# VO is fetched inside the attention stage, and two jobs of the shared expert are done ahead of the sorted blocks

## The diff under test

Three edits. The loads of VO from DRAM leave the end of the context stage and stand first on SyncE in attention; TensorE waits for them ahead of the output product of each turn's first block, and the per-head copy of VO and the semaphore of its store live on over both stages. In the expert stage `up(4)`, `up(5)` and their `silu` and `mix` go in front of the sorted blocks, and TensorE waits for `mix(5)` before the first of them.

```diff
--- before.py
+++ after.py
@@ -71,13 +71,13 @@
         cxT = sb("cxT", [P, KD, NB * S2])
         wqT = sb("wqT", [P, H // 2, D])
         kvT = sb("kvT", [P, H, NB * S2])
-        vo = sb("vo", [S2, NB, H, D])
+        vo = mem["vo_heads"]
         sd = sb("sd1", [P, TB])
         bank = [ctx.enter_context(nc.psum_tensor(f"cbank{i}", [P, HALF], F32)) for i in range(BANKS)]
         filled = sem("filled")
         act_emptied = sem("act_emptied")
         dve_emptied = sem("dve_emptied")
-        limits_done, stored, ld_vo = sem("limits_done"), sem("stored"), sem("ld_vo")
+        limits_done, stored = sem("limits_done"), mem["vo_stored"]
         sd_done, rs_done = sem("sd1_done"), sem("rs1_done")
 
         J_CTX, J_KV = 0, 1
@@ -109,15 +109,6 @@
                 emptied(sp, J_VO + (b + 1) * H // 2 - 1)
                 emptied(sp, J_VO + (b + 1) * H // 2 - 2)
                 sp.dma_start(mem["vo_dram"][b, :, :].rearrange("(h j) e -> j h e", j=S2), vo[:, b, :, :]).then_inc(stored, 16)
-            sp.wait_ge(stored, 16 * NB)
-            for b in range(NB):
-
-                vo_b, vo_to = mem["vo_dram"][b], mem["vo"][:, b]
-                sp.dma_start(vo_to[:, 0:HJ_CHUNKS - 1, :], vo_b[0:(HJ_CHUNKS - 1) * P, :].rearrange("(c p) e -> p c e", p=P)).then_inc(ld_vo, 16)
-                sp.dma_start(vo_to[0:HJ_LAST, HJ_CHUNKS - 1, :], vo_b[(HJ_CHUNKS - 1) * P:HJ, :]).then_inc(ld_vo, 16)
-
-                sp.dma_start(vo_to[HJ_LAST:HJ_LAST + 1, HJ_CHUNKS - 1, :], io["L0_xattn_bo"].unsqueeze(0)).then_inc(ld_vo, 16)
-            sp.wait_ge(ld_vo, 16 * 3 * NB)
 
         @block.tensor
         def _(pe):
@@ -973,6 +964,7 @@
         s_ps = [ctx.enter_context(nc.psum_tensor(f"s_ps{i}", [P, HALF], F32)) for i in range(SG)]
         pT_ps = [ctx.enter_context(nc.psum_tensor(f"pT_ps{i}", [P, 4, P], F32)) for i in range(2)]
         o_ps = [ctx.enter_context(nc.psum_tensor(f"o_ps{i}", [P, D], F32)) for i in range(2)]
+        ld_vo = sem("ld_vo")
         ld_experts, ones_set, warmed, zeroed = sem("ld_experts"), sem("ones_set"), sem("warmed_sqrt2"), sem("zeroed")
         x1_done = sem("x1_done")
         xT_full, xT_copied, scored = sem("xT_full"), sem("xT_copied"), sem("scored")
@@ -998,6 +990,14 @@
         @block.sync
         def _(sp):
 
+            sp.wait_ge(mem["vo_stored"], 16 * NB)
+            for b in range(NB):
+
+                vo_b, vo_to = mem["vo_dram"][b], mem["vo"][:, b]
+                sp.dma_start(vo_to[:, 0:HJ_CHUNKS - 1, :], vo_b[0:(HJ_CHUNKS - 1) * P, :].rearrange("(c p) e -> p c e", p=P)).then_inc(ld_vo, 16)
+                sp.dma_start(vo_to[0:HJ_LAST, HJ_CHUNKS - 1, :], vo_b[(HJ_CHUNKS - 1) * P:HJ, :]).then_inc(ld_vo, 16)
+
+                sp.dma_start(vo_to[HJ_LAST:HJ_LAST + 1, HJ_CHUNKS - 1, :], io["L0_xattn_bo"].unsqueeze(0)).then_inc(ld_vo, 16)
             sp.dma_start(mem["w_r"][:], io["L0_ffn_Wr"].rearrange("(k p) e -> p k e", p=P)).then_inc(ld_experts, 16)
             sp.dma_start(mem["bias"][:], io["L0_ffn_expert_bias"].unsqueeze(0).broadcast_to([P, E])).then_inc(ld_experts, 16)
             sp.dma_start(mem["rank"][:], io["c_rank"]).then_inc(ld_experts, 16)
@@ -1152,6 +1152,8 @@
             def outputs(turn, s):
                 n = turn * TURN + s
                 pe.wait_ge(added, n + 1)
+                if s == 0:
+                    pe.wait_ge(ld_vo, 16 * 3 * NB)
                 for c in range(HJ_CHUNKS):
                     w = P if c < HJ_CHUNKS - 1 else HJ_LAST + 1
                     if c % 4 == 0:
@@ -1341,7 +1343,7 @@
                 copy_x(c)
             for b in range(NB):
                 gate(b)
-            for q in range(2 * BPB):
+            for q in range(2 * BPB + 2):
                 silu(q)
             for s in range(-2, XJ - 1):
                 if s + 2 < XJ:
@@ -1349,7 +1351,7 @@
                 if s + 1 >= 0:
                     silu_slot(s + 1)
             deviations(0)
-            for q in range(2 * BPB, 2 * CH):
+            for q in range(2 * BPB + 2, 2 * CH):
                 silu(q)
             deviations(1)
             deviations(2)
@@ -1512,6 +1514,8 @@
             mix(3)
             add(2)
             add(3)
+            mix(4)
+            mix(5)
             COMBINE = {XB + 9 + 3 * i: 2 * i for i in range(BB // 2)}
             SECOND, MEASURE = ({s + by: n for s, n in COMBINE.items()} for by in (1, 2))
             for s in range(-1, XJ + 1):
@@ -1527,12 +1531,10 @@
                     combine_second(SECOND[s], SECOND[s] + 2)
                 if s in MEASURE:
                     measure(MEASURE[s], MEASURE[s] + 2)
-            mix(4)
             invert(0)
             normalize(0, 4)
-            mix(5)
+            mix(6)
             normalize(4, 8)
-            mix(6)
             combine(8, 10)
             add(4)
             measure(8, 10)
@@ -1584,7 +1586,7 @@
                 c, f = divmod(q, 2)
                 if q >= 2:
                     pe.wait_ge(mixed_s, q - 1)
-                if q == 2 * BPB:
+                if q == 2 * BPB + 2:
                     pe.wait_ge(xsT_copied, XJ)
                     pe.wait_ge(mixed_x, XJ)
                 for w, o in ((w_sg, g_ps), (w_su, u_ps)):
@@ -1655,7 +1657,10 @@
             down(0)
             up(3)
             down(1)
+            up(4)
+            up(5)
             pe.wait_ge(added, PAIRS // 2)
+            pe.wait_ge(mixed_s, 2 * BPB + 2)
             pe.wait_ge(table_done, NB)
             load_owner(0)
             for s in range(-2, XJ + 1):
@@ -1669,8 +1674,6 @@
                     turn_hid(s)
                 if s >= 1:
                     down_slot(s - 1)
-            up(4)
-            up(5)
             up(6)
             down(2)
             up(7)
@@ -1713,13 +1716,16 @@
         sb = lambda n, s, d=F32: ctx.enter_context(nc.sbuf_tensor(n, s, d))
         mem["G"] = sb("G", [P, NB, KD, HJ])
         mem["vo"] = sb("vo_in", [P, NB, HJ_CHUNKS, D])
+        mem["vo_stored"] = ctx.enter_context(nc.semaphore("vo_stored"))
         mem["upper"] = sb("upper", [P, NB * S2])
         mem["rs1"] = sb("rs1", [P, TB])
         for name, shape in (("w_gu", [P, KD, E, 2 * F]), ("w_sg", [P, KD, 2, F]), ("w_su", [P, KD, 2, F]), ("w_down", [P, FB, D]), ("w_r", [P, KD, E]), ("bias", [P, E]),
                             ("rank", [P, E]), ("before", [P, P]), ("steps", [P, E]), ("upto", [P, E, E]), ("order", [P, XB]), ("zero", [P, D])):
             mem[name] = sb(name, shape)
-        stage_context(nc, io, mem)
-        stage_attention(nc, io, mem)
+        with ExitStack() as folded:
+            mem["vo_heads"] = folded.enter_context(nc.sbuf_tensor("vo_heads", [S2, NB, H, D], F32))
+            stage_context(nc, io, mem)
+            stage_attention(nc, io, mem)
         stage_experts(nc, io, mem)
```

## The program it belongs to

```python
x = _layernorm(x + _L0_attn_ref(x, ...), axis=-1)               # the mixer, a scan over 1024 steps
x = _layernorm(x + _L0_xattn_ref(x, ctx_1024, mask_BxS2_bk1, Wq, Wkv, Wo, bo), axis=-1)
x = _layernorm(x + _L0_ffn_ref(x, Wr, Wg, Wu, Wd, Sg, Su, Sd, expert_bias), axis=-1)

# _L0_xattn_ref
q = x @ Wq
k, v = jnp.split(context @ Wkv, 2, axis=-1)
sim = jnp.einsum('bhid,bhjd->bhij', q, k) * SCALE               # 16 heads
sim = jnp.clip(jnp.where(mask[:, None, None, :], sim, max_neg), -5.0, 5.0)
out = jnp.einsum('bhij,bhjd->bhid', jax.nn.softmax(sim, axis=-1), v)
return out.transpose(0, 2, 1, 3).reshape(B, N, INNER) @ Wo + bo

# _L0_ffn_ref
logits = xf @ Wr + expert_bias
top_v, top_i = jax.lax.top_k(logits, 2)
rw = ...                                                        # softmax of the two, at their experts
h = jax.nn.silu(jnp.einsum('td,edf->tef', xf, Wg)) * jnp.einsum('td,edf->tef', xf, Wu)
out = jnp.einsum('te,ted->td', rw, jnp.einsum('tef,efd->ted', h, Wd))
out = out + jax.nn.silu(xf @ Sg) * (xf @ Su) @ Sd               # the shared expert
```

## Baseline

| what | us |
| --- | --- |
| median of 3 executions (lowest, highest) | 1777.39 (1775.70, 1781.89) |
| the profiled execution's own time | 1774.93 |
| its span | 1773.1 |
| context stage, from its first transpose to its last vector instruction | 1401.45 to 1430.29 |
| first output product of attention (L1159) starts | 1465.7 |
| expert stage, first instruction | 1610.84 |
| last indirect scatter of the first half, from its start to its landing | 2.40 |
| `up(4)` and `up(5)` on TensorE start | 1738.64 and 1742.08 |
| last vector instruction, a normalization, ends | 1770.57 |

### Profiler output for the unedited kernel

One profiled execution on the slowest core, in us unless ns is written; L12 is line 12 of the kernel. 1 busy time (PEld: TensorE's weight loads), 2 busy tenths in 40 slices (PEclk: granted clock), 3 DMA queues, 4 the chain that ended last, 5 costly groups with the idle time before them and its releaser, 6 DMA issues. The chain is left out here.

```text
span 1773.1 us, 34312 instructions
## 1 busy us (share of the span) xinstructions
PE 1625.6 (92%) x11556; PEld 1382.4 (78%) x11556; DVE 1495.4 (84%) x1234; ACT 1362.8 (77%) x2382; POOL 1313.7 (74%) x601
## 2 busy tenths in 40 slices
PE   7967999999999999999999998999999959998896
PEld 3424898888899888889888888988888837776684
DVE  7585999999999999999999999999998445554367
ACT  3556999999999999989999999999996033333242
POOL 0053899999999999999999999999999012221633
PEclk9978999999999999999999999999999979998999
DMA  8731555454544444444444454444444273000564
GB/s 300 211 7 58 164 149 146 141 149 137 188 135 137 149 146 140 148 161 137 145 147 143 143 168 139 137 149 143 142 148 152 101 229 114 0 1 6 174 207 125
DMA packets 204331, 244.51 MB, mean 138 GB/s; under 512 B 80211, under 2 KB 166447, under 8 KB 203967
## 3 DMA queue, kind: packets, MB, share of 16 engines
q1 hardware_dynamic: 184735, 217.86, 39.6%
q10 hardware_dynamic: 16416, 16.78, 2.8%
q0 software_dynamic: 3072, 8.39, 1.5%
HBM read 199.46 MB, written 42.50 MB: 136 GB/s over the span
## 5 line engine op out<-in xcount | busy, mean ns | idle before, releaser
L949 POOL TENSOR_TENSOR prod<-x,C_all 128x1024 f32<-128x1024 f32 x496 | 1174.1, 2413 | 31.0 <-DVE x L870 29.8
L870 DVE TENSOR_TENSOR_SCAN x<-decay,inp 128x1024 f32<-128x1024 f32 x512 | 1140.9, 2272 | 18.8 <-PE inp L784 9.5
L753 ACT ACTIVATE inT<-duT,B_now 128x256 f32<-128x256 f32 x1536 | 640.2, 497 | 22.8 <-PE inp L784 15.1
L793 PE MATMUL yT<-ident,prod 128*128 128x128 f32 x4096 | 550.4, 277 | 47.7 <-DVE duT L885 6.9
L759 ACT ACTIVATE decay<-delta,rates_now 128x1024 f32<-128x1024 f32 x512 | 557.8, 1137 | 2.6 <-DVE x L870 2.6
L793 PEld LDWEIGHTS yT<-ident,prod 128*128 128x128 f32 x4096 | 449.5, 141 | 106.3 <-POOL prod L949 96.4
L779 PE MATMUL inp<-ident,inT 128*128 128x128 f32 x3072 | 428.4, 276 | 19.0 <-ACT inT L753 10.1
L779 PEld LDWEIGHTS inp<-ident,inT 128*128 128x128 f32 x3072 | 346.7, 142 | 45.5 <-DVE x L870 24.5
L784 PE MATMUL inp<-B_diag,duT 128*128 128x128 f32 x2048 | 313.7, 276 | 0.8 <-DMA C_all<-C_dram 0.8
L784 PEld LDWEIGHTS inp<-B_diag,duT 128*128 128x128 f32 x2048 | 270.4, 192 | 1.2 <-DMA C_all<-C_dram 1.2
L1121 POOL TENSOR_TENSOR p<-p,den 128x1232 f32<-128x1232 f32 x16 | 36.0, 2250 | 120.0 <-DVE den L1085 120.0
(11 more groups left out here) (183 smaller groups left out, 1165.7 us busy)
## 6 DMA issues: line engine op xcount, KB each, us to landing
C_all<-C_dram SPq DMA_DIRECT2D x256, 512.0 KB, 3.8
B_diag<-diag_dram SPq DMA_DIRECT2D x256, 128.0 KB, 3.5
diag_dram<-duT ACTq DMA_DIRECT2D x2, 8192.0 KB, 26.3
xs_dram<-zero SPq DMA_DIRECT2D x2, 2944.0 KB, 17.5
eo_dram<-eo SPq DMA_DIRECT2D x46, 128.0 KB, 2.3
xs<-xs_dram SPq DMA_DIRECT2D x22, 256.0 KB, 3.3
sz_dram<-sz SPq DMA_DIRECT2D x8, 512.0 KB, 2.6
sz_q<-sz_dram SPq DMA_DIRECT2D x4, 1024.0 KB, 6.7
```

The source lines that it names most:

```text
L753: last = nc.scalar.activation(inT[n % N_T][:, c, :], chunks(quarter)[:, c, :], ACT.Identity, scale=B_now[s][:, c, col:col + 1])
L793: last = nc.tensor.matmul(yT[:, c, k * P:(k + 1) * P], prod[i % N_PROD][:, c * P:(c + 1) * P], mem["ident"][:], start=start and c % 2 == 0 ...
L870: nc.vector.tensor_tensor_scan(state[i % N_STATE][:], decay[i % N_DECAY][:], bank(at, i)[:], 0.0, ALU.mult, ALU.add).then_inc(scan_done, 1)
L949: nc.gpsimd.tensor_tensor(prod[i % N_PROD][:], state[i % N_STATE][:], C_all[n % N_C][:], ALU.mult).then_inc(prod_done, 1)
```

## Expected

Where the first edit acts, the prediction took the kernel to be bound by the load of VO. Its terms, -11.5 - 2.5 + 1.3 = -12.7 us, gave 1764.5 us, with a range of 1761.0 to 1769.0.

## Measured

Change in run time: -0.75%.

The changed kernel takes 1764.64 us (median of 4 executions, 1760.26 to 1766.42) against 1777.68 us before (4 executions). The ratio is 0.9925 with a 95% interval of 0.9909 to 0.994. In a later session (6 executions) it was 1766.52 against 1777.20 us, ratio 0.9942 (0.993 to 0.9954). The profiled execution took 1760.26 us with a span of 1758.5 us.

A forecast was written before the change was run, and what follows sets the result against it.

The forecast's parts named there:

- The predicted 11.5 us: Border between context stage and attention: with the VO load inside attention, attention starts about half a microsecond after 1430.29, gaining 11.5 us.
- the first product that needs it: Attention's first output product: moves to about 1452, while VO still lands near 1442, so nothing waits for it.
- The strongest way to a slower kernel: Attention's start: slow VO loads hold TensorE at the first output product until its old time, plus 3.2 us: 1780 us.
- forecast as 2.5: Attention's first scores: TensorE idles 2 us instead of 13.7; if its clock stays up, 2.5 us more are gained.
- the three terms: Second edit, expert stage: first transpose 3.2 us later, 1.3 us of it won back, end 0.6 us earlier against the blocks' end.
- 3.2 us later: Ahead of the sorted blocks: the first transpose moves from 1660.76 to about 1664.
- the return of TensorE 1.4 us after the second job: Ahead of the sorted blocks: silu and mix bring TensorE back 1.4 us after the jobs end, as before down(1).
- win back 1.3 us: Sorted blocks: a TensorE that has not idled wins back 1.3 of 3.2 us, so they end about 1.9 us later.
- 0.6 us was to be gained: Behind the sorted blocks: gathers wait for the blocks, so the end comes only 0.6 us earlier against their end.
- 1.3 were forecast: Second edit as a whole, expert stage: 1.9 - 0.6 = 1.3 us lost.
- forecast 12.7: Whole kernel: -11.5 - 2.5 + 1.3 = -12.7 us.

## Afterwards

### Why the prediction was right, and where its terms were off

**The main cause of the gain is the border between the context stage and attention.** Before, every engine stood idle there for 12.03 us, until the round trip of VO through DRAM was over (the small matrix that attention's output products need was stored and loaded back, and the stage ended only with the load). With the loads moved into attention the gap is 0.28 us in all five profiles of kernels that have the move. The predicted 11.5 us were 11.75. With the loads moved and nothing else changed the kernel took 1768.10 us and in a second session 1764.90, against 1777.15 and 1777.20 before: this edit carries the whole gain.

**Nothing waits for VO in its new place.** The prediction had the first product that needs it some 21 us behind the stage's start, well behind the landing of VO. It started 20.6 us behind it (1427.65 to 1448.22), without any idle time ahead. When VO landed the profile doesn't say. The strongest way to a slower kernel, slow loads that hold up this product, didn't happen.

**The clock gave attention 2.8 us, forecast as 2.5.** TensorE had idled 13.7 us at the border before. The clock granted there was 1.00 of full speed (2.4 GHz) until about 1432.5, then 0.50, the lower of the two levels (1.2 GHz), until about 1449, which takes in most of the first scores; over the border it comes to 0.59, and these scores took 6.95 us. After 2 us of idle time they took 4.41, and attention fell from 168.5 to 165.7 us. The cause is shown: with VO loaded and waited for as before, but TensorE busy with unused products during the wait, the granted clock stayed at 1.00, the first scores took 4.41 us and attention 164.0 us. The 1.7 us by which that is less again are the third block's scores: 6.00 us before and after the change, 4.30 there. The Trainium skill, "TensorE: Matmul & The Clock Gate", section "Loop structure matters more than you think", warns that a loop which lets TensorE stand idle for a DMA drops it to the lower clock. For the wait at the border the traces agree, with the fall from 1.00 to 0.50 in it. This term isn't safe, though. In one of five profiles with the loads moved the first scores still took 6.10 us and attention 167.4, a gain of 1.1 us only.

**The second edit costs time, as forecast, but more than its terms said.** Two jobs of the shared expert, of 3.44 us each, were put into 5.2 us of idle time ahead of the sorted blocks. Two of the three terms were too kind to it, one was too hard:

- The start of the sorted blocks was to come 3.2 us later (the prediction's own terms add up to 3.1) and came 3.9 us later: 12.91 us behind the start of `down(1)`, the last job ahead of them before, instead of 9.06 in the mean. The step that failed is the return of TensorE 1.4 us after the second job, which held only for `silu` and `mix`, the work on ScalarE and VectorE that follows a job: the register load that reads the first block's owner, which had been hidden in the wait for the sorted rows, now stood behind the wait for `mix`. With that load moved ahead of `down(1)` the distance fell to 12.05 us, so it is 0.86 us.
- A TensorE that hasn't idled was to win back 1.3 us, a figure for which the prediction gave no row. It won back 1.6 in the means of the profiles and 2.3 in the closest pair (one profile with the loads alone moved and one of the full change, alike up to `down(1)`), where the sorted blocks ran at a granted clock of 1.00 instead of 0.96. It isn't safe: with the jobs moved and VO left in place they ran at 0.98 and took 78.37 us, against 78.51 in the kernel before.
- Behind the blocks 0.6 us was to be gained, and it was 0.1 to 0.3. The step is right, that the gathers hold the end once the products are gone; its size is not. The last gather was taken to land within 2.4 us, the figure of a scatter, though the trace of the kernel before has 3.0 us in the median for its gathers. In the changed kernel the last one lands 2.75 us after its start and is used at 2.84, and before the change the vector work that used it started 2.95 us after the gather. So two chains ended 0.1 us apart: in the kernel before TensorE's products and the vector work behind them ended last, and with 6.9 us of products gone the gathers did, hardly any earlier. In a kernel with all products in their old place (the one with TensorE kept busy over the border) VectorE waited 0.21 us for the last gather even so. The Trainium skill, "DMA: Bandwidth & Descriptors", section "Anatomy of one DMA — SWDGE (gpsimd) path", gives a time per transfer of 2.0 us plus the bytes at 436 GB/s; for a gather's 131 KB that is an estimate of 2.3 us, and the measured 2.75 us decides.

In sum the second edit costs 2.2 us by the means of the profiles and 1.35 in the closest pair, where 1.3 were forecast. With the two jobs alone the kernel was 0.23% slower (0.09% to 0.38%), which shows the sign.

**The sum.** 11.75 + 2.8 - 2.2 = 12.4 us, forecast 12.7; the medians fell by 13.0 us in the first session and 10.7 in the second. That the sum is so close is in part luck, as 0.25 us too little at the border and 0.3 too little for the clock stood against 0.9 too little for the cost of the second edit. The 14.6 us between the first two profiles are more than the sum: 2.9 of them arose in the scan and the context stage, whose work is the same, and are not shown to come from the change.

### What to carry to other kernels

A wait for a transfer at the end of a stage where all engines meet costs every engine what is left of it, here 12.03 us. Moved to the first instruction that reads the data, it cost nothing here, and it saved the slow restart of TensorE on top. Filling an idle time with work from behind can be a gain only if the work fits, if the chain that sets the end holds that work, and if nothing that was hidden in the idle time (here a register load of 0.86 us) comes out: 6.9 us of products were taken from behind the blocks and the end came 0.1 to 0.3 us earlier, though they stood on the chain that ended last, as a row of gathers that starts behind the last block ended only 0.1 us before that chain. Taking work off the last chain gains no more than the distance to the next one. Where two edits come together, time each alone: here one carried all the gain and the other gave 2 us of it away.

### What the runs showed of the hardware that was not expected

- The routing part of the expert stage, with the same instructions, takes 25.3 and 25.5 us to its first scatter in two profiles and 28.1 to 28.8 us in six, at a mean granted clock of 0.85 in one of the former and 0.79 in one of the latter up to the end of `down(1)`. In steps of 2 us the granted clock of the six is 0.50 for 12 or 14 us on end, that of the two for 4 us at most. An idle time of TensorE of 4 us stands at its head in all of them. What decides between the two lengths was not found. It is a part of the spread of 5 to 10 us between executions of one kernel; another part lies ahead of the context stage, whose start was anywhere from 1399.9 to 1407.8 us.
- An idle time of the same length does not always have the same price. After 2.0 us without work, the third block's scores took 6.00 us in the kernel before and after the change, and 4.30 us where TensorE had been kept busy over the border; in three other profiles with the loads moved and no such products it took 5.4 to 5.6. Likewise the first scores after 1.96 us of idle time took 4.41 us in four profiles and 6.10 in one.
- A register load of TensorE costs 0.86 us when it stands alone behind a wait, and nothing that the trace shows in the kernel before, where it was done at about 1656.3 and TensorE waited for the sorted rows until 1660.76.
